# A GNN kernel's preamble: a deeper ring of one-hot buffers, in-degree matmuls in two blocks, shifts as masked copies, and row gathers held until the histogram is done

## What was changed

The four histogram buffers become 24, which lie in groups 72 to 97 of `early`; ScalarE clears that part after the histogram, and GpSimd's gathers from the ninth group on wait for the histogram's end. The in-degree matmuls of each half run in one block of 98, at histogram steps 0 and 18 (`TURN` was 40, `LAST` 80). Each ladder's shift (a multiplication and a multiply-add, each for two halves, through a second buffer) becomes one predicated copy in place. The row number `srow`, which nothing reads, goes.

```diff
+        DEPTH = 24
+        AHEAD = 8
+        CLEAN = 72
+        FIRST, REST = CLEAN // 8, (G - CLEAN) // 2
+        TURN, LAST = 18, 56
+        hist_hot, hist_hotc = [], []
+        for k in range(DEPTH):
+            at = CLEAN * 2 * D + k * (P + G * B) // 2
+            pair = early_flat[:, at:at + (P + G * B) // 2].bitcast(BF16)
+            hist_hot.append(pair[:, 0:P])
+            hist_hotc.append(pair[:, P:P + G * B])
+        assert CLEAN * 2 * D + DEPTH * (P + G * B) // 2 <= G * 2 * D and (G - CLEAN) % 2 == 0
...
             pool.sem_inc(bias_parts, 1)
-            pool.wait_ge(f_clean, CLEANS)
+            pool.wait_ge(f_clean, FIRST)
             pool.wait_ge(slots_set, 1)
...
+                    if s == 0 and g == AHEAD:
+                        pool.wait_ge(f_hist, NC)
+                    if s == 0 and g == CLEAN:
+                        pool.wait_ge(f_clean, FIRST + REST)
...
             def digits(of, n):
                 step(nc.vector.tensor_tensor(bits_i[0:n, :, :], of.rearrange("p (h o) -> p h o", o=1).to_broadcast([n, 2, 7]),
                                              powers[0:n, :].rearrange("p (o b) -> p o b", o=1).to_broadcast([n, 2, 7]), AND))
-                nc.vector.tensor_scalar(bit[0:n, :, :], bits_i[0:n, :, :], 0.0, None, ALU.is_gt)
-                step(nc.vector.tensor_scalar(nbit[0:n, :, :], bits_i[0:n, :, :], 0.0, None, ALU.is_equal))
+
+            def slide(of, n, b, first, end):
+                step(nc.vector.copy_predicated(of[:, :, first:end], bits_i[0:n, :, b:b + 1].to_broadcast([n, 2, end - first]),
+                                               of[:, :, first + SHIFTS[b]:end + SHIFTS[b]]))
...
+            step(nc.vector.tensor_scalar(place_i[0:EP, :], place_i[0:EP, :], P - 1, P - 1, AND, ALU.bitwise_xor))
             digits(place_i[0:EP, :], EP)
...
+            step(nc.vector.scalar_tensor_tensor(run[:, :, P - 1:WIDE], ck, 0.0, word, ALU.is_gt, ALU.mult))
+            first = P - 1
             for b, shift in enumerate(SHIFTS):
-                width += shift
-                a, moved = run[b % 2], run[(b + 1) % 2]
-                for h in range(2):
-                    last = nc.vector.tensor_scalar(kept[:, h, 0:width], a[:, h, PAD:PAD + width], nbit[0:EP, h, b:b + 1], None, ALU.mult)
-                step(last)
-                for h in range(2):
-                    last = nc.vector.scalar_tensor_tensor(moved[:, h, PAD:PAD + width], a[:, h, PAD - shift:PAD - shift + width], bit[0:EP, h, b:b + 1],
-                                                          kept[:, h, 0:width], ALU.mult, ALU.add)
-                step(last)
+                first -= shift
+                slide(run, EP, b, first, WIDE)
...
             dve.wait_ge(tiles_picked, 1)
-            width = HN
-            source = pB[0][0:G, :].rearrange("p (h n) -> p h n", h=2)
+            step(nc.vector.tensor_copy(slid, pB[0][0:G, :].rearrange("p (h n) -> p h n", h=2)))
             for b in range(6, -1, -1):
-                shift = SHIFTS[b]
-                width = SLOTS + shift - 1
-                moved = slid[b % 2]
-                for h in range(2):
-                    last = nc.vector.tensor_scalar(stay[:, h, 0:width], source[:, h, 0:width], nbit[0:G, h, b:b + 1], None, ALU.mult)
-                step(last)
-                for h in range(2):
-                    last = nc.vector.scalar_tensor_tensor(moved[:, h, 0:width], source[:, h, shift:shift + width], bit[0:G, h, b:b + 1],
-                                                          stay[:, h, 0:width], ALU.mult, ALU.add)
-                step(last)
-                source = moved
+                slide(slid, G, b, 0, SLOTS + SHIFTS[b] - 1)
...
-            bits(t0, sidx, 2, P - 1, SHR, AND)
-            step(nc.vector.tensor_copy(srow[:, :, :], t0[:, :, :]))
...
             def hots(t, k):
 
-                wait(dve, f_hist, t - 3)
-                nc.vector.tensor_scalar(hot[k % 2][:, k // 2, :], iota_b[:, 0:P], hrow[:, t:t + 1], None, ALU.is_equal)
-                nc.vector.tensor_scalar(hotc[k % 2][:, k // 2, :], iota_c[:, :], hcol[:, t:t + 1], None, ALU.is_equal).then_inc(f_hot, 1)
+                wait(dve, f_hist, t - DEPTH + 1)
+                nc.vector.tensor_scalar(hist_hot[k], iota_b[:, 0:P], hrow[:, t:t + 1], None, ALU.is_equal)
+                nc.vector.tensor_scalar(hist_hotc[k], iota_c[:, :], hcol[:, t:t + 1], None, ALU.is_equal).then_inc(f_hot, 1)
...
             places(0)
             for t in range(TURN):
-                hots(t, t % 4)
+                hots(t, t % DEPTH)
             dve.wait_ge(f_in, 1)
             places(1)
             for t in range(TURN, LAST):
-                hots(t, t % 4)
+                hots(t, t % DEPTH)
 
             dve.wait_ge(f_in, 2)
             step(nc.vector.tensor_scalar(deg_in, pD[0][:, 0:G * B], 1.0, None, ALU.add))
             nc.vector.reciprocal(ndst[:, :], deg_in).then_inc(f_recip, 1)
             for t in range(LAST, LAST + 6):
...
             for t in range(LAST + 10, NC):
-                hots(t, t % 4)
+                hots(t, t % DEPTH)
 
...
         def fast_scalar(act):
...
+            def zeros(part):
+                cols = part.shape[1]
+                return nc.scalar.activation(part.rearrange("p (o d) -> p o d", d=P),
+                                            ones[:, :].rearrange("p (o d) -> p o d", o=1).to_broadcast([P, cols // P, P]), ACT.Copy, scale=0.0)
...
+                zeros(part).then_inc(padded, 1)
+            for k in range(FIRST):
+                zeros(early_flat[:, k * 8 * 2 * D:(k + 1) * 8 * 2 * D]).then_inc(f_clean, 1)
...
+            act.wait_ge(f_hist, NC)
+            for k in range(REST):
+                if k == REST // 2:
+                    act.wait_ge(f_recip, 2)
+                    nc.scalar.activation(nsrc[:, :], nsrc[:, :], ACT.Sqrt).then_inc(f_norm, 1)
+                zeros(early_flat[:, (CLEAN + 2 * k) * 2 * D:(CLEAN + 2 * k + 2) * 2 * D]).then_inc(f_clean, 1)
...
             def hist(t, k, start=False, stop=False):
                 pe.wait_ge(f_hot, t + 1)
-                nc.tensor.matmul(pA[1][:, 0:G * B], hot[k % 2][:, k // 2, :], hotc[k % 2][:, k // 2, :], start=start, stop=stop).then_inc(f_hist, 1)
-
-            def degrees_in(h, first, end):
-                for g in range(first, end):
+                nc.tensor.matmul(pA[1][:, 0:G * B], hist_hot[k], hist_hotc[k], start=start, stop=stop).then_inc(f_hist, 1)
+
+            def degrees_in(h):
+                pe.wait_ge(f_hp, h + 1)
+                for g in range(G):
                     last = nc.tensor.matmul(pD[0][64 * h:64 * h + 64, B * g:B * g + B], hp[:, g, :], hi[:, g, :], start=True, stop=True)
-                return last
+                last.then_inc(f_in, 1)
             for t in range(NC):
-                hist(t, t % 4, start=t == 0, stop=t == NC - 1)
-                h, k = divmod(t, TURN)
-                if h < 2 and k < TURN - 2:
-                    if k == 0:
-                        pe.wait_ge(f_hp, h + 1)
-                    last = degrees_in(h, G * k // (TURN - 2), G * (k + 1) // (TURN - 2))
-                    if k == TURN - 3:
-                        last.then_inc(f_in, 1)
+                if t in (0, TURN):
+                    degrees_in(t // TURN)
+                hist(t, t % DEPTH, start=t == 0, stop=t == NC - 1)
```

More of the change, by code:

```diff
@@ L188, in gnn @@
         PAD = P // 2
-        WIDE = PAD + P + CAP
+        WIDE = P - 1 + CAP
+        REACH = WIDE + PAD
         SHIFTS = [1 << b for b in range(7)]
@@ L208, in gnn @@
         fill = sb("fill", [P, 2]); over = sb("over", [P, 2]); place0 = sb("place0", [P, 2]); place_i = sb("place_i", [P, 2], I32); chunk_i = sb("chunk_i", [P, 2], I32); chunk = sb("chunk", [P, 2])
-        bits_i = sb("bits_i", [P, 2, 7], I32); bit = sb("bit", [P, 2, 7]); nbit = sb("nbit", [P, 2, 7])
+        bits_i = pB[1][:, 0:14].bitcast(I32).rearrange("p (h b) -> p h b", h=2)
         row_base = sb("row_base", [P, 2]); base16 = sb("base16", [P, 2])
@@ L227, in gnn @@
         dcode = sb("dcode", [P, 2, G])
-        srow = sb("srow", [P, 2, G]); scol = sb("scol", [P, 2, G])
+        scol = sb("scol", [P, 2, G])
         dq = sb("dq", [P, 2, G], BF16)
@@ L252, in gnn @@
         dst_of_i, low_of_i = [flat(mT[1])[0:EP, 2 * k * CAP:2 * (k + 1) * CAP].bitcast(I32).rearrange("p (h n) -> p h n", h=2) for k in range(2)]
-        run = [late_flat[0:EP, 2 * k * WIDE:2 * (k + 1) * WIDE].rearrange("p (h n) -> p h n", h=2) for k in range(2)]
-        kept = late_flat[0:EP, 4 * WIDE:4 * WIDE + 2 * (P + CAP)].rearrange("p (h n) -> p h n", h=2)
+        run = late_flat[0:EP, 0:2 * REACH].rearrange("p (h n) -> p h n", h=2)
         to_chunk = [flat(ga[0])[0:EP, k * 2 * G:(k + 1) * 2 * G].rearrange("p (h c) -> p h c", h=2) for k in range(2)]
@@ L258, in gnn @@
         hrow = sb("hrow", [P, G]); hcol = sb("hcol", [P, G])
-        slid = [late_flat[0:G, 2 * k * HN:2 * (k + 1) * HN].rearrange("p (h n) -> p h n", h=2) for k in range(2)]
```

(68 more changed lines are left out.)

## The program it belongs to

```python
def _graphconv(h, src_idx, dst_idx, W, b, n_nodes):
    ones = jnp.ones_like(src_idx, dtype=h.dtype)
    deg_out = jax.ops.segment_sum(ones, src_idx, num_segments=n_nodes)
    deg_in = jax.ops.segment_sum(ones, dst_idx, num_segments=n_nodes)
    norm_src = jax.lax.rsqrt(jnp.maximum(deg_out, 1.0))
    norm_dst = jax.lax.rsqrt(jnp.maximum(deg_in, 1.0))
    hs = h * norm_src[:, None]
    msgs = hs[src_idx]
    agg = jax.ops.segment_sum(msgs, dst_idx, num_segments=n_nodes)
    return agg * norm_dst[:, None] @ W + b
...
h = jax.nn.relu(_graphconv(x, src_idx, dst_idx, W1, b1, n))
h = jax.nn.relu(_graphconv(h, src_idx, dst_idx, W2, b2, n))
...
edge_new = _mlp(jnp.concatenate([x[src], x[dst]], axis=-1), We1, be1, We2, be2)
agg = jax.ops.segment_sum(edge_new, dst, num_segments=x.shape[0])
mesh_new = _mlp(jnp.concatenate([x, agg], axis=-1), Wn1, bn1, Wn2, bn2)
```

## Where the time went without the edit

| what | before |
|---|---|
| median of three runs | 1450.99 us |
| the profiled execution: its time, its span | 1452.03 us, 1450.3 us |
| TensorE busy | 1254.5 us (87%) |
| VectorE busy | 1176.7 us (81%) |
| ScalarE busy | 983.2 us (68%) |
| GpSimd busy | 855.8 us (59%) |
| gathers into `early` (GpSimd) | 196, 217.1 us busy, 1108 ns each |

### Its profile

How to read it: one execution, slowest core, us unless ns; L and a number is a source line. 1 busy time by engine, 2 the same in 40 slices (tenths; PEclk the granted TensorE clock), 3 DMA queues, 4 the chain that set the end, 5 groups by cost and what they waited for, 6 DMA issues and landing times.

```text
span 1450.3 us, 36474 instructions
## 1 busy us (share of the span) xinstructions
PE 1254.5 (87%) x7786; PEld 941.6 (65%) x7786; DVE 1176.7 (81%) x4559; ACT 983.2 (68%) x2676; POOL 855.8 (59%) x823
## 2 busy tenths in 40 slices
PE   1177699999999787777878499999999999999997
PEld 0133377777787666666666377777777777777774
DVE  7888888888888599999999478777777777778776
ACT  4300377777777487878777467777777777777776
POOL 2087777774000577777776377766666666666650
PEclk9999999999999899999999799999999999999999
DMA  1010477776666588888888323333333333333332
GB/s 36 1 35 22 115 207 207 209 219 201 195 186 200 169 265 261 264 261 267 263 263 267 123 75 105 111 109 108 106 98 108 108 109 109 103 101 109 108 106 72
DMA packets 154744, 216.87 MB, mean 150 GB/s; under 512 B 45230, under 2 KB 60240, under 8 KB 154696
## 3 DMA queue, kind: packets, MB, share of 16 engines
q1 hardware_dynamic: 127208, 189.93, 42.2%
q0 software_dynamic: 25088, 25.85, 7.5%
q10 hardware_dynamic: 2400, 0.59, 0.2%
HBM read 163.80 MB, written 78.04 MB: 167 GB/s over the span
## 4 chain that ended last, share of the span: by engine, by line
PE 70%; DVE 16%; issue 5%; ACT 4%; DMA 2%; SPq 1%; DVEq 0%; ACTq 0%; POOL 0%; POOLq 0%
PE pA L1407 8%; PE pD L1487 6%; PE pB L1454 6%; PE pC L1493 6%; PE pC L1495 6%; PE pB L1449 5%; PE pA L1421 5%; PE pC L1407 4%; PE pB L1459 3%; PE pB L1460 3%; PE pA L1429 3%; PE pA L1430 3%; DVE fst L1141 3%; PE pA L1355 3%; DVE fhot L1124 2%
## 5 line engine op out<-in xcount | busy, mean ns | idle before, releaser
L866 POOL DMA_INDIRECT early<-in_x_dram,sidx x196 | 217.1, 1108 | 106.2 <-issue 94.9
L866 POOL DMA_INDIRECT ga<-hs_tab,sidx x100 | 119.0, 1190 | 177.3 <-DMA hs_tab<-go 133.7
L1449 PEld LDWEIGHTS pB<-w,aT 128*128 128x128 f32 x1568 | 205.9, 192 | 23.3
L1449 PE MATMUL pB<-w,aT 128*128 128x128 f32 x1568 | 206.6, 275 | 0.0
L1266 ACT COPY aT<-pA 128x512 f32<-128x512 f32 x196 | 114.9, 586 | 88.8 <-PE pA L1407 83.4
L866 POOL DMA_INDIRECT ga<-x_tab,sidx x100 | 101.1, 1011 | 92.9 <-issue 70.8
L1201 DVE TENSOR_TENSOR aT<-pC,early 128x512 f32<-128x512 f32 x98 | 67.8, 691 | 88.2 <-PE pC L1407 88.2
L866 POOL DMA_INDIRECT late<-hs_tab,sidx x96 | 109.3, 1139 | 41.2 <-issue 41.2
L866 POOL DMA_INDIRECT late<-x_tab,sidx x96 | 96.6, 1006 | 61.9 <-issue 61.3
L1254 ACT ACTIVATE go<-early,fnm,frs 128x128 f32<-128x128 f32 x300 | 125.7, 486 | 1.9 <-DVE fnm L1117 1.9
L866 POOL DMA_INDIRECT ga<-x_tab,didx x100 | 105.1, 1051 | 30.5 <-issue 30.5
(11 more groups left out here) (285 smaller groups left out, 3508.4 us busy)
## 6 DMA issues: line engine op xcount, KB each, us to landing
early<-in_x_dram SPq DMA_DIRECT2D x97, 256.0 KB
hs_tab<-go SPq DMA_DIRECT2D x50, 256.0 KB
gx<-hs_tab SPq DMA_DIRECT2D x50, 256.0 KB
x_tab<-go SPq DMA_DIRECT2D x50, 256.0 KB, 3.3
gx<-x_tab SPq DMA_DIRECT2D x50, 256.0 KB
gx<-in_x_dram SPq DMA_DIRECT2D x49, 256.0 KB
out_dram<-go SPq DMA_DIRECT2D x49, 256.0 KB, 2.4
late<-in_x_dram SPq DMA_DIRECT2D x48, 256.0 KB
```

The lines of the kernel that those rows point to most:

```text
L866: nc.gpsimd.indirect_dma_start(out=dest, out_offset=None, in_=(x, hs_tab, x1_tab)[s][:, :], in_offset=bass.IndirectOffsetOnAxis(ap=index, ...
L1449: last = nc.tensor.matmul(pB[g.b][:, i * P:(i + 1) * P], aT[g.b][:, i * P:(i + 1) * P], (w1 if s == 0 else w2)[:, :], start=False, stop=i ...
```

## Measured

Run time went down by 2.2%.

The kernel takes 1419.81 us, the median of four runs (1419.23 to 1421.71), against 1451.01 us for the kernel before in the same session. The ratio is 0.978, with a 95% interval of 0.9768 to 0.9792: 31.2 us less. The profiled spans, 1450.3 and 1418.2 us, differ by 32.1 us; the profiled execution of the kernel before was 1 us above its median.

What follows compares the result with a forecast made beforehand. The prediction took VectorE's work in the serial preamble as the bound: 22 us off the histogram stage and 10 us off the ladders make 32 us, 31 kept, from 1451.01 us to 1420 us; range 1411 to 1430 us.

Steps and rivals of the forecast that it cites:

- The preamble is a serial chain: Preamble: nothing of phase 0 runs beside it, so whatever VectorE saves there comes off the end.
- The histogram stage would go from 82.1 to 60 us: First one-hots to histogram's end: VectorE runs nearly unheld with 24 buffers and in-degree blocks, 22 us less.
- the reciprocal and the split of the roots: Histogram stage: VectorE's in-degree reciprocal and split of the roots, estimated at about 7 us of the 60.
- the 18 pairs: Histogram stage: the first block of in-degree matmuls fits behind 18 pairs of one-hots, at 0.39 us a pair.
- VectorE mostly waited in this stage: Histogram stage before the change, 82.1 us: VectorE mostly waits; two one-hots take 0.39 us when nothing holds them.
- Four buffers and the matmuls between the histogram's: Old histogram stage: with four buffers and in-degree matmuls between the histogram's, TensorE hands buffers back more slowly.
- The shifts and the dropped operations: Both ladders of shifts, with bit masks and unread row number gone: 10 us less.
- 4 to 5 were expected: Second ladder: seven predicated copies and one copy out of PSUM take 4 to 5 us, against 8.7 before.
- Held gathers: No gathers beside the one-hots saves a little more; holding them should not cost time in phase 0.
- the strongest way to a slower kernel: Phase 0: loads and gathers together slow 90 groups by 0.4 us each, 36 us lost, 1455 us; slower: chance 0.03.
- The 1 us kept for waits not seen: Whole gain: of the 32 us total only 31 us were forecast, leaving room for unseen waits.
- the full 32 us of the sum: Total predicted gain: 22 us from the histogram stage and 10 us off the two ladders.

## Looking back

### Why the prediction was right

The prediction was 1420 us and the kernel takes 1419.81. The main cause of the gain is that TensorE no longer alternates between histogram and in-degree matmuls while VectorE waits for it. With the alternation put back, 24 buffers kept, the kernel took 1441.0 us, 21.2 us more, and VectorE stood 10.31 us in each half of the in-degrees; the histogram steps at which the halves begin and end had moved back with it, which alone changed nothing (1419.74 us). The other 10 us came from the two ladders of shifts. That 1420 was met to 0.2 us is in part luck: its terms were rounded to the microsecond, and the four runs alone spread over 2.5 us.

- **The preamble is a serial chain, so what VectorE saves there comes off the end.** Right. The histogram was read 32.05 us earlier, phase 1's first load came 32.21 us earlier, and the profiled span is 32.1 us shorter. With the old shifts put back alone the kernel took 1429.53 us; the 9.4 us by which the traces differ at the histogram came back whole.
- **The histogram stage would go from 82.1 to 60 us, VectorE's own work.** Right: 60.18 us. Pairs of one-hots ran at 0.39 us, the two in-degree one-hots took 7.2 us each, which leaves 7.6 us where 7 had been estimated for the reciprocal and the split of the roots, and the 18 pairs (7.1 us) covered the first block of matmuls (5.39 us). That VectorE mostly waited in this stage was too strong: before the change it was busy 69.0 of 82.2 us, with many short waits between.
- **Four buffers and the matmuls between the histogram's made TensorE hand buffers back slowly.** Right as a pair, but the prediction didn't say which of the two. The runs do. With the matmuls interleaved and 24 buffers, a step of one histogram and two or three in-degree matmuls took TensorE 0.64 or 0.69 us, and each half of the in-degrees 33.3 us, to 0.01 us as long as with four buffers. So the old wait was TensorE's own time, not the round trip through four buffers. With four buffers and blocks the kernel took 1429.74 us: VectorE stopped 4.34 us behind each block. The ring of 24 is worth 10 us, but only together with the blocks; undone one by one the two cost 9.9 and 21.2 us, more together than the 21.9 us that the stage gained. Where the halves begin and end is worth nothing: with the blocks at histogram steps 0 and 40 in place of 0 and 18, the kernel took 1419.74 us.
- **What a step costs.** In a block an in-degree matmul takes 5.39/98 = 0.055 us, and histogram matmuls in a row start 0.33 us apart while TensorE is at the lower of its two clock levels, 0.17 us at the higher. The alternating steps ran at the lower level: each histogram matmul is 0.51 us long there; where such matmuls start 0.33 us apart each is 0.53 us long, and where they start 0.17 us apart, 0.33 us. One histogram and 2.6 in-degree matmuls would then be 0.33 + 0.14 = 0.47 us; the alternating step takes 25.5/38 = 0.67 us, 0.20 more, which is about 15 us over 76 steps. The higher clock isn't what the blocks won: all at the lower level, 38 histogram matmuls and a block would be 38 x 0.33 + 5.4 = 17.9 us, an estimate from these figures, against 25.5. About half of the 0.20 us lies between a histogram matmul and the in-degree one behind it (0.44 us, from 70.30 to 70.74 us in that run, instead of 0.33), the rest on the way back. What inside TensorE takes them was not tried and stays open.
- **The shifts and the dropped operations would give 10 us.** Right: the stage began 10.17 us earlier, and 9.36 us of that went when the old shifts were put back. Seven predicated copies took 3.59 us, 0.51 each, and 4.28 us with the copy out of PSUM, where 4 to 5 were expected.
- **Held gathers would save a little and cost nothing in phase 0.** Right. With the gathers let go the histogram ended 2.0 us later and the kernel took 1421.08 us. In phase 0 TensorE was busy 49.77 of 50 us beside 37 gathers and 49.05 of 50 us beside none, so the loss that was named as the strongest way to a slower kernel, 0.4 us a group, did not appear.
- **The 1 us kept for waits not seen.** The runs don't tell whether it was needed: the medians differ by 31.2 us, the profiled spans by the full 32 us of the sum, and 1 us is within the scatter of the runs.

Why held gathers help shows in the traces. A gather issued at 63.24 us, beside VectorE's one-hots of 6.69 us that began at 61.91, took 6.23 us where others take 1.0; and beside unheld gathers some one-hots take 0.45 us instead of 0.31. The Trainium skill, page "SBUF — State Buffer", section "Who interferes with whom", says that VectorE and GpSimd share a pair of ports, for some of VectorE's operations, and that the order of issue decides who is blocked. By that rule either engine can be the one that waits, and the trace agrees: the gather lost 5.2 us in the one place, the one-hot 0.14 us in the other. That the earlier start always wins it doesn't show: a gather issued at 75.96 us, 0.24 us ahead of the second in-degree one-hots, took 7.79 us, and these kept their 6.69 us.

### What to carry to other kernels

When two engines pass buffers back and forth, look at what the slower one does per step before the ring is made deeper: with short matmuls of another kind between, 24 buffers didn't shorten the stretch at all, and with these in one block the same 24 were worth 10 us. A block of other work is free if the ring holds as many steps as the block lasts and the blocked engine is the faster one afterwards; here the block lasts 5.4 us against 0.39 us a pair, so by this arithmetic, not tried, 14 pairs would do, and TensorE then catches up at 0.33 us a matmul or less. In a serial preamble, chains of small VectorE operations are paid in full, and an operation that replaces four (a predicated copy in place) takes half a ladder's time off.

### What had not been expected

- Gathers and one-hots lock into a common beat. In the changed kernel, beside the first 18 pairs of one-hots, the gathers start every 1.57 us, four pairs of 0.39 us, and it is the gather that is longer (1.27 us instead of 1.0) while the one-hots keep their 0.31 to 0.32 us. At the end of the histogram with gathers let go, gathers start every 1.32 us, take 1.0 us, and it is the one-hots that are longer. What decides which of the two pays was not tried.
- TensorE's clock rose in the middle of the histogram and fell again. Stretches of the changed kernel (columns: busy us of TensorE, its weight loads, VectorE, ScalarE, GpSimd; granted clock; DMA):

```profile
79.00:83.50 4.50, 0.28 (x2) 0.00 (x0) 4.47 (x3) 0.00 (x0) 4.50 (x1) 1.00 0.00 0
83.50:88.20 4.70, 4.66 (x99) 4.65 (x100) 4.70 (x25) 0.00 (x0) 3.79 (x4) 0.62 0.10 22
88.20:98.50 10.30, 9.71 (x39) 3.98 (x38) 10.30 (x54) 0.00 (x0) 7.79 (x7) 0.84 0.08 20
98.50:122.00 23.50, 16.45 (x47) 5.16 (x47) 22.71 (x92) 1.13 (x2) 0.00 (x0) 0.78 0.17 41
```

The first grant on record lies at 77.76 us, and the clock column reads 1.00 for all time ahead of it, for want of a record. TensorE was at the lower level (1.2 GHz) until then, its first histogram matmuls 0.33 us apart, and before the change for the whole histogram, with matmuls 0.51 us long: there the first record lies at 165.01 us. Matmuls of the histogram's shape show the two levels, here from the kernel before:

```profile
162.22 0.53 PE L1438 MATMUL pD<-hotc,hot 128*128 128x392 bf16 x1
162.55 0.53 PE L1439 MATMUL pD<-hotc,hot 128*128 128x392 bf16 x1
...
165.56 0.33 PE L1438 MATMUL pD<-hotc,hot 128*128 128x392 bf16 x1 [0.38 <-DVE srows_i L1179]
165.72 0.33 PE L1439 MATMUL pD<-hotc,hot 128*128 128x392 bf16 x1
```

They start 0.33 us apart ahead of 165 us and 0.16 us behind it, 392 columns at about 1.2 and 2.4 GHz, though the column reads 1.00 for both. In the changed kernel TensorE stood still for most of 4.5 us from 79.0 us on, the grant fell at 84.6 us, and to the end of the histogram it was part of the time at the lower level (0.62 to 0.84 in the stretches). It cost nothing here, since VectorE sets the pace: it is busy 22.71 of the last 23.5 us, and its pair takes 0.39 us where a histogram matmul takes 0.33 us even at the lower level.
